# Expert stage: gate logits from the normalized rows, the output bias as a bf16 product, and a new order on the engines

### What is the reference?

```python
def _L1_ffn_ref(x, Wg, ln_scale, ln_bias, W1, b1, W2, b2):
    B, T, D, E, H = (8, 256, 128, 8, 32)
    LN_EPS = 1e-05
    xt = x.reshape(Bs * Ts, Ds)
    logits = xt @ Wg.T
    top1 = jnp.argmax(logits, axis=-1)
    mu = jnp.mean(xt, axis=-1, keepdims=True)
    var = jnp.mean(jnp.square(xt - mu), axis=-1, keepdims=True)
    xhat = (xt - mu) * jax.lax.rsqrt(var + LN_EPS)
    ...
    for each expert e:
        h = jax.nn.gelu((xhat * s_e + b_e) @ w1 + bb1, approximate=False)
        out = h @ w2 + bb2
        y = y + (top1 == e)[:, None] * out
...
x = _layernorm(x + _L1_xattn_ref(...))
x = _layernorm(x + _L1_ffn_ref(x, ...))
```

### Which lines change?

- The raw transposition, its copy and its semaphores go. The logits are computed from the normalised, turned rows (`xhT`).
- The one-hot is written three times side by side (columns 0 to 23), is copied from PSUM once, as bf16, and this copy serves the masks and the bias. The second copy (`hot_b`, VectorE) goes.
- `b2` is split into three bf16 parts stacked on 24 partitions, so that one bf16 product sums them. The split is made once, in the setup, by seven VectorE instructions; two more weight loads bring the copies.
- PE's list: the normalised turn of s+1 now stands after the one-hot turn and ahead of the outputs of s-1. ScalarE: gelu ahead of the one-hot copy. VectorE: the inner moments of s+2 now stand right behind the normalisation of s+1, ahead of the residual of s-1.

```diff
-                sp.dma_start(b2[0:EXPERTS, :], w["b2"]).then_inc(w_loaded, DMA)
+                for k in range(3):
+                    sp.dma_start(b2_rows[EXPERTS * k:EXPERTS * k + EXPERTS, k, :], w["b2"]).then_inc(w_loaded, DMA)
...
-                sp.wait_ge(w_loaded, 7 * DMA)
+                sp.wait_ge(w_loaded, 9 * DMA)
...
+                dve.wait_ge(w_loaded, 9 * DMA)
+                nc.vector.tensor_copy(b2_part[0][:, :, :], b2_rows[:, :, :]).then_inc(b2_split, 1)
+                dve.wait_ge(b2_split, 1)
+                nc.vector.tensor_tensor(b2_rest[0][:, :, :], b2_rows[:, :, :], b2_part[0][:, :, :], ALU.subtract)\
+                  .then_inc(b2_split, 1)
...
+                nc.vector.tensor_tensor(b2[:, :], b2_part[1][:, 0, :], b2_part[2][:, 2, :], ALU.add).then_inc(b2_split, 1)
                 dve.wait_ge(cols, 2)
                 nc.vector.tensor_tensor(b1_col[:, :], m_ps[0][:, 0:ROWS], b1_part[:, :], ALU.add).then_inc(biased, 1)
...
             def load_x(m):
                 if m.from_(2):
-                    sp.wait_ge(xh_ps, m.n - 1)
+                    sp.wait_ge(x_hat_done, HALF * (m.n - 1))
...
             def step(s):                      # ScalarE
-                if s.after(1).live(STEPS):
-                    copy_xT(s.after(1))
                 if s.live(STEPS):
+                    gelu(s)
                     copy_hot(s)
-                    gelu(s)
                 if s.after(1).live(STEPS):
                     copy_xhT(s.after(1))
...
-                nc.vector.tensor_tensor(one_hot[:, :, 0:EXPERTS], rank[:, :].unsqueeze(1).to_broadcast(shape),
-                                        best[:, :].unsqueeze(2).to_broadcast(shape), ALU.is_equal).then_inc(routed, 1)
-
-            def copy_hot_b(m):
-                dve.wait_ge(hot_sb, m.n + 1)
-                if m.from_(1):
-                    dve.wait_ge(m_done, m.n)
-                nc.vector.tensor_copy(hot_b[:, :], hot[:, m.u, :]).then_inc(hot_b_sb, 1)
+                thrice = [P, HALF, 3, EXPERTS]
+                nc.vector.tensor_tensor(one_hot[:, :, 0:3 * EXPERTS].rearrange("p t (k e) -> p t k e", e=EXPERTS),
+                                        rank[:, :].unsqueeze(1).unsqueeze(1).to_broadcast(thrice),
+                                        best[:, :].unsqueeze(2).unsqueeze(2).to_broadcast(thrice), ALU.is_equal)\
+                  .then_inc(routed, 1)
...
             def step(s):                      # VectorE
-                if s.live(STEPS):
-                    copy_hot_b(s)
                 if s.after(1).live(STEPS):
                     normalise_inputs(s.after(1))
+                if s.after(2).live(STEPS):
+                    inner_moments(s.after(2))
                 if s.after(-1).live(STEPS):
                     residual(s.after(-1))
                 if s.live(STEPS):
                     mask(s)
                 if s.after(1).live(STEPS):
                     route(s.after(1))
-                if s.after(2).live(STEPS):
-                    inner_moments(s.after(2))
                 if s.after(-1).live(STEPS):
                     moments(s.after(-1))
...
-            def turn_x(m):
...
             def step(s):                      # PE
-                if s.after(1).live(STEPS):
-                    turn_x(s.after(1))
                 if s.live(STEPS):
                     hidden(s)
                     turn_hot(s)
+                if s.after(1).live(STEPS):
+                    turn_x_hat(s.after(1))
                 if s.after(-1).live(STEPS):
                     outputs(s.after(-1))
                 if s.live(STEPS):
                     masks(s)
                 if s.after(1).live(STEPS):
-                    turn_x_hat(s.after(1))
                     logits(s.after(1))
```

More of the change, by code:

```diff
@@ L2374, in top1_experts @@
         w2 = sb("w2", [P, ROWS, P])
-        b2 = sb("b2", [32, P])
+        b2 = sb("b2", [32, P], BF16)
+        b2_rows = sb("b2_rows", [32, 3, P])
+        b2_part = [sb(f"b2_part{k}", [32, 3, P], BF16) for k in range(3)]
+        b2_rest = [sb(f"b2_rest{k}", [32, 3, P]) for k in range(2)]
         spread = sb("spread", [32, ROWS, PER_ROW, E_HID], BF16)
@@ L2381, in top1_experts @@
         x_hat = sb("x_hat", [P, 2, HALF, P])
-        xT, xhT = sb("xT", [P, 2, HALF * P]), sb("xhT", [P, 2, HALF * P])
+        xhT = sb("xhT", [P, 2, HALF * P])
         top, best = sb("top", [P, HALF]), sb("best", [P, HALF])
@@ L2385, in top1_experts @@
         one_hot = sb("one_hot", [P, HALF, 32], BF16)
-        hot = sb("hot", [32, 2, HALF * P])
-        hot_b = sb("hot_b", [32, HALF * P], BF16)
+        hot = sb("hot", [32, 2, HALF * P], BF16)
         hid = sb("hid", [P, ROWS, HALF * P])
@@ L2405, in top1_experts @@
         x_loaded, res_loaded, stored = map(sem2, ("x_loaded", "res_loaded", "stored"))
[L2406 to L2409, removed]
+        xh_ps, l_done, hot_done, h_done, m_done, y_done = map(
+            sem, ("xh_ps", "l_done", "hot_done", "h_done", "m_done", "y_done"))
+        xhT_sb, hot_sb, gelu_done = map(sem, ("xhT_sb", "hot_sb", "gelu_done"))
+        in_stats, in_mv, routed, own_done, b2_split = map(sem, ("in_stats", "in_mv", "routed", "own_done", "b2_split"))
         res_done, stat_done, mv_done = map(sem, ("res_done", "stat_done", "mv_done"))
@@ L2440, in _ @@
                 nc.vector.memset(gate_rows[:, :], 0.0).then_inc(filled, 1)
-                nc.vector.memset(b2[:, :], 0.0).then_inc(filled, 1)
+                nc.vector.memset(b2_rows[:, :, :], 0.0).then_inc(filled, 1)
                 nc.vector.memset(spread[:, :, :, :], 0.0).then_inc(filled, 1)
@@ L2453, in _ @@
                                         ALU.mult).then_inc(biased, 1)
+                dve.wait_ge(w_loaded, 9 * DMA)
[3 more added lines that the diff above has]
+                  .then_inc(b2_split, 1)
+                dve.wait_ge(b2_split, 2)
+                nc.vector.tensor_copy(b2_part[1][:, :, :], b2_rest[0][:, :, :]).then_inc(b2_split, 1)
+                dve.wait_ge(b2_split, 3)
+                nc.vector.tensor_tensor(b2_rest[1][:, :, :], b2_rest[0][:, :, :], b2_part[1][:, :, :], ALU.subtract)\
+                  .then_inc(b2_split, 1)
+                dve.wait_ge(b2_split, 4)
+                nc.vector.tensor_copy(b2_part[2][:, :, :], b2_rest[1][:, :, :]).then_inc(b2_split, 1)
+                nc.vector.tensor_tensor(b2_part[1][:, 0, :], b2_part[0][:, 0, :], b2_part[1][:, 1, :], ALU.add)\
+                  .then_inc(b2_split, 1)
+                dve.wait_ge(b2_split, 6)
+                nc.vector.tensor_tensor(b2[:, :], b2_part[1][:, 0, :], b2_part[2][:, 2, :], ALU.add).then_inc(b2_split, 1)
                 dve.wait_ge(cols, 2)
@@ L2458, in _ @@
             def _(pe):
-                pe.wait_ge(w_loaded, 7 * DMA)
+                pe.wait_ge(w_loaded, 9 * DMA)
                 nc.tensor.transpose(l_ps[:, 0:32], gate_rows[:, :], c.ident[0:32, 0:32])
@@ L2551, in _ @@
         def _(act):
[L2552 to L2556, removed]
             def copy_xhT(m):
@@ L2561, in copy_xhT @@
                     act.wait_ge(h_done, ROWS * (m.n - 1))
+                    act.wait_ge(l_done, m.n - 1)
                 nc.scalar.activation(xhT[:, m.u, :], turned[:, :], ACT.Copy).then_inc(xhT_sb, 1)
@@ L2567, in copy_hot @@
                     act.wait_ge(y_done, m.n - 1)
-                    act.wait_ge(hot_b_sb, m.n - 1)
+                    act.wait_ge(m_done, m.n - 1)
                 nc.scalar.activation(hot[:, m.u, :], hot_ps[0:32, :], ACT.Copy).then_inc(hot_sb, 1)
@@ L2701, in _, with turn_x_hat @@
         def _(pe):
-            def turn_x(m):
-                pe.wait_ge(x_loaded[m.u], DMA * (m.i + 1))
+            def turn_x_hat(m):
+                pe.wait_ge(x_hat_done, HALF * (m.n + 1))
                 if m.from_(1):
                     pe.wait_ge(xhT_sb, m.n)
[L2706 to L2712, removed]
                 for t in range(HALF):
@@ L2717, in logits @@
             def logits(m):
-                pe.wait_ge(xT_sb, m.n + 1)
+                pe.wait_ge(xhT_sb, m.n + 1)
                 if m.from_(1):
@@ L2721, in logits @@
                 for t in range(HALF):
-                    ins = nc.tensor.matmul(l_ps[:, EXPERTS * t:EXPERTS * t + EXPERTS], xT[:, m.u, P * t:P * t + P],
+                    ins = nc.tensor.matmul(l_ps[:, EXPERTS * t:EXPERTS * t + EXPERTS], xhT[:, m.u, P * t:P * t + P],
                                            gate_cols[:, 2 * EXPERTS:3 * EXPERTS], start=True, stop=True)
@@ L2735, in masks @@
             def masks(m):
-                pe.wait_ge(hot_b_sb, m.n + 1)
+                pe.wait_ge(hot_sb, m.n + 1)
                 if m.from_(1):
@@ L2739, in masks @@
                 for k in range(ROWS):
-                    ins = nc.tensor.matmul(m_ps[k][:, :], spread[:, k, :, :].rearrange("p e f -> p (e f)"), hot_b[:, :],
+                    ins = nc.tensor.matmul(m_ps[k][:, :], spread[:, k, :, :].rearrange("p e f -> p (e f)"), hot[:, m.u, :],
```

### What did one profiled run look like?

One profiled execution on the slowest core, in us unless ns is written; L12 is line 12 of the kernel. 1 busy time (PEld: TensorE's weight loads), 2 busy tenths in 40 slices (PEclk: granted clock), 3 DMA queues, 4 the chain that ended last, 5 costly groups with the idle time before them and its releaser, 6 DMA issues. The chain is left out here.

```text
span 1917.9 us, 41380 instructions
## 1 busy us (share of the span) xinstructions
PE 1448.2 (76%) x15285; PEld 979.6 (51%) x15285; DVE 1282.2 (67%) x3068; ACT 808.5 (42%) x1170; POOL 725.2 (38%) x635
## 2 busy tenths in 40 slices
PE   3898478888737444889889888888738777754997
PEld 1666335554436433466666566665524544533665
DVE  5898346767748432788778787887626767754675
ACT  1333155555401111555555555555415555521332
POOL 4577402224233120234454444444410224241565
PEclk9999789999955556999999999999968999966998
DMA  1122345555336103112122021120034556522232
GB/s 44 51 76 71 88 80 143 134 123 133 98 98 193 42 7 101 39 29 45 33 47 56 25 45 51 29 45 12 12 93 104 129 125 159 123 78 67 77 93 62
DMA packets 204945, 146.70 MB, mean 76 GB/s; under 512 B 18724, under 2 KB 177667, under 8 KB 204772
## 3 DMA queue, kind: packets, MB, share of 16 engines
q1 hardware_dynamic: 162660, 122.45, 25.4%
q10 hardware_dynamic: 41600, 20.97, 3.9%
q0 software_dynamic: 512, 0.85, 0.2%
HBM read 70.51 MB, written 26.74 MB: 51 GB/s over the span
## 5 line engine op out<-in xcount | busy, mean ns | idle before, releaser
L1930 POOL TENSOR_TENSOR l_attn_p_lo<-l_attn_prob,l_attn_p_hi 64x1024 f16<-64x1024 f32 x64 | 184.6, 2885 | 379.8 <-ACT l_attn_p_hi L2028 379.8
L538 DVE TRANSPOSE_TENSOR_REDUCE l_xattn_mt<-l_xattn_score 128x32 f32<-128x1024 f32 x128 | 159.0, 1242 | 106.5 <-PE l_xattn_score L692 105.1
L479 ACT ACTIVATE l_xattn_prob<-l_xattn_score 128x1024 f32<-128x1024 f32 x128 | 130.9, 1023 | 187.6 <-PE l_xattn_score L707 187.6
L2019 ACT ACTIVATE l_attn_prob<-l_attn_score 128x1024 f32<-128x1024 f32 x64 | 65.5, 1024 | 170.3 <-PE l_attn_score L2246 170.2
L2262 PE MATMUL l_attn_score<-l_attn_v_hi,l_attn_p_hi 128*128 128x65 f16 x896 | 91.2, 196 | 58.2 <-issue 48.7
L415 POOL TENSOR_SCALAR l_xattn_var_eps<-l_xattn_mv 128x8 f32<-128x8 f32 x16 | 9.8, 610 | 327.5 <-DVE l_xattn_mv L584 327.5
L2213 PE MATMUL l_attn_bank<-l_attn_wv,l_attn_xT 128*128 128x512 f32 x256 | 132.1, 598 | 1.9 <-issue 1.2
L2284 PE MATMUL l_attn_extra<-l_attn_wo,l_attn_oT 128*128 128x128 f32 x1024 | 129.4, 279 | 3.4 <-ACT l_attn_oT L2009 2.5
L2028 ACT ACTIVATE l_attn_p_hi<-l_attn_score 64x1024 f16<-64x1024 f32 x128 | 130.3, 1018 | 1.6
L2284 PEld LDWEIGHTS l_attn_extra<-l_attn_wo,l_attn_oT 128*128 128x128 f32 x1024 | 120.4, 192 | 19.1 <-issue 15.8
L2262 PEld LDWEIGHTS l_attn_score<-l_attn_v_hi,l_attn_p_hi 128*128 128x128 f16 x896 | 83.8, 98 | 66.2 <-issue 62.0
(11 more groups left out here) (355 smaller groups left out, 3822.0 us busy)
## 6 DMA issues: line engine op xcount, KB each, us to landing
q_st<-l_xattn_q_hi SPq DMA_DIRECT2D x128, 64.0 KB
k_st<-l_xattn_k_hi SPq DMA_DIRECT2D x32, 256.0 KB, 5.1
l_xattn_num<-l_xattn_av SPq DMA_DIRECT2D x32, 256.0 KB, 5.2
l_xattn_x_res<-after_l_attn ACTq DMA_DIRECT2D x16, 512.0 KB, 4.0
l_xattn_rec<-l_xattn_recs SPq DMA_DIRECT2D x64, 128.0 KB
after_l_xattn<-l_xattn_y SPq DMA_DIRECT2D x16, 512.0 KB, 6.7
l_ffn_x<-after_l_xattn SPq DMA_DIRECT2D x32, 256.0 KB, 2.8
l_xattn_x<-after_l_attn ACTq DMA_DIRECT2D x12, 512.0 KB
```

The lines of the kernel that those rows point to most:

```text
L479: nc.scalar.activation(prob[:, t2, :], score[t2][:, :, :].rearrange("p a c -> p (a c)"), ACT.Exp)\
L538: nc.vector.tensor_reduce(mt[:, :], score[t2][:, :, :].rearrange("p a (c q) -> p (a c) q", q=32), AX.X, ALU.max, apply_transpose=True).the ...
L1930: nc.gpsimd.tensor_tensor(p_lo[64:128, t2, :, 1, :], prob[64:128, t2, :, :], p_hi[64:128, t2, :, 1, :], ALU.subtract).then_inc(p_lo1_ok, 1)
```

### How fast was the old version?

| what | us |
|---|---|
| median of three runs | 1917.53 |
| the profiled execution: its own time, its span | 1919.62, 1917.9 |
| the stage: its first load issued, its steps begin, end | 1745.0, 1751.2, 1917.9 |
| one steady step, start of its raw turn to the next | 8.69 (1777.35 to 1786.04) |
| of it on PE: raw turn, hidden, one-hot turn | 0.38, 1.92, 0.33 |
| of it on PE: outputs, masks, normalised turn, logits | 4.03, 0.62, 0.39, 1.02 |
| PE busy in that step, granted clock | 8.69, 1.00 |
| VectorE busy in that step | 6.50 |
| eleven steps, 1786.04 to 1884.78, mean | 8.98 |
| granted clock, 1751 to 1760, 1768 to 1777.35, 1800 to 1820 | 0.50, 0.84, 0.91 |

### What was predicted before the run?

The prediction took a ring of PE and VectorE, 9.0 to 9.1 us a step, as the bound: ring +2, setup about +3, end about -3 and clock +3 us gave 1922 us, range 1903 to 1941.

### Did it help?

The edit cost 1.2% of the run time.

The change makes the kernel slower: 1936.3 us median (1924.46 to 1948.96, 10 runs) against 1912.78 us (10 runs) before, ratio 1.0122, 95% interval [1.0089, 1.0155]. The profiled execution after took 1933.23 us, span 1931.5. Its expert stage begins 13.0 us earlier than that of before (first load issued at 1732.03 in place of 1745.00, behind unchanged sublayers whose time varies from execution to execution), so the stage itself is to be compared: 172.9 us before, 199.5 after.

| part of the stage, us | before | after |
|---|---|---|
| setup: first load issued to first moments | 6.28 | 9.50 |
| from there to the masks of quarter 1 | 24.20 | 20.96 |
| masks of quarter 1 to masks of quarter 15 | 124.28 | 153.51 |
| from there to the end | 18.14 | 15.50 |
| sum | 172.90 | 199.47 |

What follows compares the result with a forecast made beforehand.

Steps and rivals of the forecast that it cites:

- +2 was counted for the ring: Expert stage: steps perhaps 0.1 to 0.2 us longer than the 8.98 of before, in some 13 steps, so +2 us.
- The likeliest of the three outcomes: Whole kernel: within 0.5% of before at 0.46, against slower at 0.34 and faster at 0.20.
- The step won't become 7.0 us; the new order closes a ring: Steady step: PE alone would need 7.0 us, but its turn of s+2 waits through VectorE for the outputs of s-1.
- 0.1 was forecast: PE's bias product: 0.1 us in bf16, where a float32 pair holds PE for 0.42 us.
- 9.0 to 9.1 us a ring: Steady step: VectorE's 5.4 us, turn 0.4, outputs 2.9 and signals about 0.3; about the 8.98 us of before.
- VectorE's part, put at 5.4: Ring on VectorE: residual to end of route 2.93 us, moments 1.36, normalisation 1.11, together 5.4.
- Turn and outputs, put at 3.3: Ring on PE: the turn adds 0.4 us and the outputs 2.9, the last product's run included.
- I count another 3 us for the clock, up to 20: Steps where PE's new wait halves the clock: another 3 us likeliest, up to 20.
- a wait of 1.9 us in each step: Steady step: PE waits about 1.9 us for the normalised rows.
- Setup +3, end -3: Setup: two loads and seven small VectorE instructions, about +3 us; end: no turn ahead, cheaper bias, about -3.
- If VectorE's part is shorter than I add up, PE stays the limit at 7.1 us a step, about 1896 us: Strongest way to the other side: shorter VectorE part of the ring, 13 steps each 1.6 us less, about 1896 us.

### Why was the prediction right in kind and too low?

It said 1922 us, in a range of 1903 to 1941, with a ring of PE and VectorE that keeps the step from becoming shorter: 4.5 us more than the 1917.53 of three runs before. The measured median is 1936.3 us, 1.22% or 23.5 us over the 1912.78 of ten runs. So the mechanism was forecast and its price was not: about 9 us for the longer ring with the setup, where +2 was counted for the ring and nothing net for setup and end, and about 15 for the clock, where 3 were counted. That 1936.3 lies in the range is in part luck: the range ended 23.5 us above its base, just as far as the kernel rose, and the base was 4.75 us above the median of ten runs. The likeliest of the three outcomes, at 0.46, was put as a time within 0.5% of before.

- **The main cause, as it is now shown.** With the change PE turns quarter s+2 ahead of the outputs of s. The turn waits for VectorE to take the residual of s-1, mask, route, take moments and normalise, and that residual waits for the outputs of s-1. At full clock this ring takes 9.7 us a step (9.94 and 9.48 in turn, with filling work on PE), where PE alone needed 8.69 before and 7.8 with the turn behind the outputs. In about every second step PE stands still for 2.0 to 2.7 us, and behind that its granted clock falls from the full 2.4 GHz to 1.2, so that the step after takes 10.9 to 13.0 us. On average a step takes 11.08 us, against 8.93 before. Moving the turn alone back behind the outputs took the kernel to 1897.14 us, 0.69% under before; taking the output moments out of the ring, with PE's list as changed, to 1901.79.
- **"The step won't become 7.0 us; the new order closes a ring": right, with PE's own share a little too low.** In a full-clock step after the change PE is busy for 7.29 us, where 7.0 were forecast: the raw turn is gone, and a float32 bias pair that held PE for 0.42 us is a bf16 product that holds it for 0.16 (0.1 was forecast). With the ring cut, steps at full clock take 7.76 us, 7.53 of them busy; with the ring, the shortest of 13 takes 9.20.
- **"9.0 to 9.1 us a ring": too short by 0.6 to 0.9.** VectorE's part, put at 5.4, takes 6.0 (residual at 1851.09, normalised rows done at 1857.10). The missing 0.6 are gaps, not work: 0.35 in place of 0.15 between the statistics and their aggregation, and 0.44 ahead of the normalisation, which follows the close of the loop in every second step (the rings with filling work take 9.94 and 9.48 us in turn). The sum took its pieces from the old order, where the first gap was 0.15 us and the cast of the one-hot stood between the moments and the normalisation. Why the first gap grew isn't shown. Turn and outputs, put at 3.3 with the signals at 0.3 more, take 3.7 from the turn's start to the last bias product's end, and 0.2 more to the residual.
- **"I count another 3 us for the clock, up to 20": the term that was most too small.** It was named but sized as an accident of some steps, beside a wait of 1.9 us in each step. It comes in a pattern of two: a full-clock step waits 2.0 to 2.7 us and loses the clock, the slow step that follows waits little (0.6 us once) or not at all and wins it back. Nine products that nobody reads, put into the wait, took the kernel from 1.0122 of before to 1.0046; so the clock cost some 0.76% of 1913 us, about 15 us (an estimate; the two 95% intervals leave some 7 us to either side), and the rest, about 9, is the longer ring (13 steps of 0.8 us) with the setup, less what ramp and end save. The Trainium skill, "TensorE: Matmul & The Clock Gate", section "HAM oscillation — how this bites in real kernels", describes such a pattern with longer waits, for a DMA: the wait in each round of a loop lets the clock fall, and the next round starts at half rate. Here the trace agrees, with 1.00 and 0.52 in neighbouring steps, except that the waits, for VectorE, are of 2.0 to 2.7 us, and that only every second round pays, since a slow round has little or no wait.
- **"Setup +3, end -3": right.** The setup went from 6.28 to 9.50 us; from the last masks to the end it went from 18.14 to 15.50. The ramp behind the setup became 3.2 us shorter, which wasn't forecast.
- **"If VectorE's part is shorter than I add up, PE stays the limit at 7.1 us a step, about 1896 us": didn't happen, and no run reached 7.1.** With the output moments taken out of the ring the kernel took 1901.79 us, but PE still waits for VectorE in 11 of 13 steps of 8.19 us. With the turn behind the outputs PE is the limit, at 7.76 us a step at full clock and 8.24 on average. That this kernel's 1897.14 us lies so near 1896 is luck: it is 13 us under the 1910.24 timed beside it, where about 21 under 1917.53 were counted.

Left open: which of the savings (raw turn, bias product, single one-hot copy) makes how much of the 1897 us, and where the clock's other falls come from (the last section); neither was tried.

### What carries over to other kernels?

When work is moved in one engine's fixed list, draw the ring: from the moved piece back through what it waits for to the piece now behind it. If the ring takes longer than the first engine's own list, the step becomes the ring's length, however much was saved on that engine. And a wait of PE can be priced twice: once by its length, and once by the work that runs at half clock after it. Here waits of 2.0 to 2.7 us had both prices; shorter ones (0.6 to 1.1 us) had only the first in most steps, with a clock of 1.00 in 11 of 13.

### What did the runs show of the hardware?

- Adding work made the kernel faster: nine bf16 products of 480 columns in each step (2.00 us) took the granted clock over 13 steps from 0.75 to 0.97, and the median from 1936.3 to 1917.47 us.
- Over 13 steps, waits of 0.6 to 1.1 us in 11 of them left the clock at 0.97; waits of 2.0 to 2.7 in about every second step went with 0.75; waits in every step, of 1.4 to 4.1, with 0.65.
- The clock also falls where there is no such wait: with the turn moved back, one step took 9.43 us at a clock of 0.82 and its neighbour 7.76 at 1.00, with PE busy for 9.20 and 7.53 of them (four of 13 steps were like the first); and before the change it was 0.91 from 1800 to 1820 with PE busy throughout. The runs don't show why.

```profile
1779.20:1788.63 9.43, 9.20 (x43) 5.42 (x42) 6.46 (x29) 2.44 (x4) 7.37 (x11) 0.82 0.37 110
1788.63:1796.39 7.76, 7.53 (x44) 4.78 (x43) 6.29 (x28) 2.44 (x4) 4.08 (x7) 1.00 0.24 70
```

These two rows are the windows view of the kernel with the turn behind the outputs, from one turn to the next.
